# Scatters issued fewer units behind their gathers in two passes of a graph network kernel

### What is the reference?

```python
h = relu(layernorm(x))                                   # layer 0: two SAGE convolutions
h = mean_aggr(h[src], dst) @ Wl1.T + bl1 + h @ Wr1.T
h = relu(h)
h = mean_aggr(h[src], dst) @ Wl2.T + bl2 + h @ Wr2.T
x = x + h
h = relu(layernorm(x))                                   # layer 1: gated messages
edge_input = concatenate([h[src], edge_attr])
messages = gelu(edge_input @ mW1 + mb1) @ mW2 + mb2
gates = sigmoid(gelu(edge_input @ gW1 + gb1) @ gW2 + gb2)
aggregated = segment_sum(messages * gates, dst)
update = gelu(concatenate([h, aggregated]) @ uW1 + ub1) @ uW2 + ub2
x = x + layernorm(h + update) * ln_g + ln_b
```

### What does the change do?

Two numbers change, both lags of Pool's scatter behind its gather. In pass 2 Pool issues the scatter of unit t-5 after the gather of unit t, where it issued that of unit t-7. In pass 3 it is unit t-8 instead of t-9. All transfers, sizes, buffers and waits stay; only their order on Pool differs.

```diff
@@ second_pass, gpsimd
                     def put(u):
                         ...
                         pool.wait_ge(result, u + 1)
                         scatter(pool, u, second.rearrange("r (h d) -> (r h) d", h=2), half_i,
                                 by_tile(sums[:, u % 4, :]), scattered[u % 4])
 
-                    ticks(UNITS, (0, fetch), (7, put))
+                    ticks(UNITS, (0, fetch), (5, put))
@@ third_pass, gpsimd
                         pool.wait_ge(result, u + 1)
                         scatter(pool, u, third, row_i, by_tile(sums[:, u % 3, :]), scattered[u % 3])
 
-                    ticks(UNITS, (0, fetch), (9, put))
+                    ticks(UNITS, (0, fetch), (8, put))
```

### Where does the old version spend its time?

One profiled execution on the slowest core, in us unless ns is written; L12 is line 12 of the kernel. 1 busy time (PEld: TensorE's weight loads), 2 busy tenths in 40 slices (PEclk: granted clock), 3 DMA queues, 4 the chain that ended last, 5 costly groups with the idle time before them and its releaser, 6 DMA issues. The chain is left out here.

```text
span 2076.4 us, 30521 instructions
## 1 busy us (share of the span) xinstructions
PE 1561.9 (75%) x9094; PEld 1236.5 (60%) x9094; DVE 1131.7 (55%) x4673; ACT 1004.0 (48%) x2550; POOL 1374.6 (66%) x1288
## 2 busy tenths in 40 slices
PE   0567777777748777887674799998899857878785
PEld 0356665666636666675553477777777736656564
DVE  0455556555613222233221688787777528787886
ACT  0355656565622222232220588887787524454454
POOL 0617777777767777777776567777777745555553
PEclk9778878888868888898886799999998978888887
DMA  7996877854429999996662688888777467777773
GB/s 196 243 249 181 219 209 210 217 154 140 113 67 289 280 283 285 309 304 198 209 190 60 207 272 256 272 273 267 257 261 256 152 227 257 250 262 240 256 263 108
DMA packets 371978, 464.19 MB, mean 224 GB/s; under 512 B 258292, under 2 KB 284148, under 8 KB 371752
## 3 DMA queue, kind: packets, MB, share of 16 engines
q1 hardware_dynamic: 327912, 385.10, 61.6%
q0 software_dynamic: 43904, 77.15, 13.2%
HBM read 260.42 MB, written 205.01 MB: 224 GB/s over the span
## 5 line engine op out<-in xcount | busy, mean ns | idle before, releaser
L451 PE MATMUL psum<-ones,ident 128*128 128x512 f32 x468 | 235.2, 646 | 132.6 <-PEq L412 49.4
L477 POOL DMA_INDIRECT work<-in_x,src_i x196 | 195.2, 996 | 111.4 <-issue 111.1
L482 POOL DMA_INDIRECT first<-work,half_i x196 | 196.4, 1002 | 103.5 <-issue 58.5
L477 POOL DMA_INDIRECT work<-second,src_i x196 | 193.0, 985 | 86.2 <-issue 57.6
L721 ACT ACTIVATE work<-work,shift,rstd 128x96 f32<-128x96 f32 (+1 forms) x392 | 150.2, 454 | 195.5 <-DVE shift L690 195.5
L477 POOL DMA_INDIRECT work<-first,src_i x196 | 196.6, 1003 | 70.7 <-issue 58.5
L482 POOL DMA_INDIRECT third<-work,row_i x196 | 197.8, 1009 | 59.9 <-issue 56.5
L482 POOL DMA_INDIRECT second<-work,half_i x196 | 197.6, 1008 | 59.7 <-issue 58.8
L451 PEld LDWEIGHTS psum<-ones,ident 128*128 128x128 f32 x468 | 92.5, 210 | 225.3 <-issue 169.6
L1509 POOL TENSOR_TENSOR rstd<-var_eps,minus_half 128x8 f32<-128x8 f32 x49 | 108.7, 2218 | 176.2 <-DVE var_eps L1552 176.2
L470 DVE SCALAR_TENSOR_TENSOR aggs<-follows,aggs,psum 97x128 f32<-97x128 uint8 x585 | 199.0, 340 | 1.2
(11 more groups left out here) (125 smaller groups left out, 3875.0 us busy)
## 6 DMA issues: line engine op xcount, KB each, us to landing
work<-in_x SPq DMA_DIRECT2D x96, 384.0 KB
work<-first SPq DMA_DIRECT2D x48, 768.0 KB
work<-second SPq DMA_DIRECT2D x48, 768.0 KB
both<-work SPq DMA_DIRECT2D x48, 768.0 KB
same<-both SPq DMA_DIRECT2D x48, 768.0 KB
first<-fill SPq DMA_DIRECT2D x25, 750.0 KB, 10.4
second<-fill SPq DMA_DIRECT2D x25, 750.0 KB
third<-zeros SPq DMA_DIRECT2D x25, 750.0 KB
```

What stands on the lines that cost most here:

```text
L451: nc.tensor.matmul(by_tile(bank(7, 512)), ident[:, :], ones[:, :].rearrange("p (a i) -> p a i", a=1).broadcast_to([P, Q, P]), start=True, ...
L477: pool.indirect_dma_start(to[:, k, :], None, table, at).then_inc(done, 16)
L482: pool.indirect_dma_start(table, at, of[:, k, :], None).then_inc(done, 16)
```

### How fast was the old version?

| | |
|---|---|
| time, median of 3 runs | 2079.59 us (2076.51 to 2081.99) |
| profiled execution: time, span | 2078.01 us, 2076.4 us |
| PE, PEld, DVE, ACT, POOL busy | 75%, 60%, 55%, 48%, 66% of the span |
| pass 2, Pool's first gather to the end of its last scatter | about 621 to 1135 us |
| pass 3, the same | about 1142 to 1671 us |

### What did the forecast say?

The prediction took Pool, issuing indirect transfers, to bound passes 2 and 3. Its stalls of 2.7 + 4 + 3, about 10 us, gave a forecast of 2089 us, range 2081 to 2095.

### What happened to the run time?

About level: a run takes 0.45% more time than it did.

With the new lags the kernel took 2090.82 us (median of 13 runs), the kernel before 2081.00 us beside it: a ratio of 1.0045, 95% interval 1.0030 to 1.0061, so 9 to 10 us slower. (A ratio given here need not be the quotient of the medians beside it.) The profiled execution has a span of 2088.5 us against 2076.4. Pass 1, which did not change, accounts for 2.3 us of that gap (Pool's first gather of pass 2 starts at 623.47 us instead of 621.17). Pass 4 takes 0.3 us more, and the gap between the passes 2 and 3 is 0.7 us shorter. The rest, 10.1 us, belongs to passes 2 and 3.

The account below looks back on a forecast made before the run.

Parts of the forecast that it names:

- the head of pass 2: Pass 2 up to its first scatter: Pool is free at 652.6, the first sum ready at 655.3, a stall of 2.7 us.
- the tail of pass 3: Pass 3 behind its last gather: unit 44's scatter comes up before its sum, up to 5 us of stall, counted as 3.
- the head of pass 3: Pass 3 up to its first scatter: a 7.8 us stall replaces 3.76 us of Pool idling, about 4 us more.
- The step on Pool as the bound: Passes 2 and 3: Pool, issuing 392 indirect transfers in each, bounds them; busy 394 of 514 us and 390 of 529.
- no later scatter of pass 2 would stall: Pass 2 after its first scatter: sums have 8 to 12 us in hand, so no more stalls.
- The way to be not slower: Passes 2 and 3: earlier sums and rarer long Pool transfers take the stalls back, 2079 us; chances faster 0.07, same 0.27.
- VectorE's shorter waits for landed scatters give nothing: VectorE's waits, 44 us in pass 2 and 12 us in pass 3, shrink without gain, since it has slack against Pool.

### Why was the prediction right?

The forecast was 2089 us, about 10 us above before; the kernel took 2090.82 us against 2081.00. The forecast added up stalls of Pool at three places: the head of pass 2 and of pass 3 (up to the first scatter) and the tail of pass 3 (behind the last gather).

**The main cause.** In passes 2 and 3 Pool issues indirect transfers one after another and is what ends each pass: before the change the 392 transfers of pass 2, 394 us in sum, and 119 us of idle time between them, all but 2 us of it the pauses of 0.30 us, made up its 513.4 us. In pass 3 Pool idled 21 us beyond its pauses, 19 of them in the head. A shorter lag takes no work from it. It only brings a scatter closer to the moment at which its sum is ready, and at the ends of a pass the sum was not ready: Pool's idle time grew by 3.8 us in the head of pass 2, 3.7 us in the head of pass 3 and 6.8 us in the tail of pass 3 (net, in the profiled execution). With the new lags at the ends of the passes alone the kernel took 2089.23 us; with them in the middle alone it took 2078.36 us, both against 2079.50.

**The step on Pool as the bound** held. The Trainium skill says, in "DMA: Bandwidth & Descriptors", section "SWDGE vs HWDGE vs iDMA", that GpSimd itself computes the descriptors of such transfers before a DMA engine moves a byte. The trace fits that: each indirect transfer of these passes holds Pool for 0.94 us or more, and Pool goes on to the next one long before VectorE can use the rows (3.1 us after the last gather of pass 3 was issued, in the kernel before). That it is descriptors that fill this time, no run shows.

**The head of pass 2**, forecast as a stall of 2.7 us, was 3.8 us: the last gather ahead of the first scatter ended at 654.2 us and the first sum was ready at 657.5, and Pool started the scatter 0.8 us after that, which the forecast had left out. That no later scatter of pass 2 would stall held as well, but with less to spare than the 8 to 12 us of the forecast: in the kernel after the later sums of that pass were ready 10 to 17 us ahead in the middle and as little as 0.6 us ahead in the tail. With pass 2 changed alone the kernel took 2080.89 us against 2079.50, which is not told from no change.

**The head of pass 3**, forecast as about 4 us, was 3.7 us. The stall at the first scatter itself cost 5.1 us more than the idle time it replaced (8.6 against 3.5); shorter idle times at three gathers ahead of it gave 1.4 us back, which the forecast did not have. With the head of pass 3 changed alone the kernel took 2083.35 us against 2080.64 (ratio 1.0018, interval 1.0003 to 1.0033), about 4 us by the ratio.

**The tail of pass 3** is the term that was mis-sized: I counted 3 us, and the stalls were 6.8 us. The forecast said "up to 5 us" and then cut it without a row to rest on. The trace of the kernel before gives it directly. These are Pool's last gather of pass 3, VectorE's start on it, and the scatter of unit 44, whose sum is ready at 1645.45:

```profile
1618.73 0.95 POOL L477 DMA_INDIRECT work<-second,src_i  x1 [0.30 <-issue]
...
1622.77 0.56 DVE L1150 TENSOR_TENSOR work<-work 128x384 f32<-128x384 f32 x1 [0.52 <-DMA work<-second,src_i]
...
1646.19 0.96 POOL L482 DMA_INDIRECT third<-work,row_i  x1 [0.30 <-issue]
```

VectorE's program has a fixed order too: it takes up the rows of the last unit, 48, before it finishes the sums of units 42 to 44. From the end of the last gather to the sum of unit 44 the kernel before needs 25.8 us (1619.68 to 1645.45); the scatters of five units, 39 to 43, at 5.1 us each fill 25.5 of them. With one unit fewer only 20.4 are filled, so at least 5.4 us of stall were to be had from the trace of before. In the kernel after, the stalls were 3.7 us before unit 43's scatter and 3.1 us before unit 44's. The remainder came with the landing of the last gather: VectorE could start on it 4.9 us after Pool's last issue (1630.28 to 1635.14), where it had been 3.1 us; from there to the sum of unit 44 the chain took 22.5 us against 22.7. The Trainium skill puts the fixed cost of a transfer issued by GpSimd at about 2.0 us ("DMA: Bandwidth & Descriptors", section "Anatomy of one DMA — SWDGE (gpsimd) path"); here 3.1 and 4.9 us were measured beside the row traffic. These stretches are not quite the page's quantity: they begin only when the issue has ended, and they hold the moving of the rows; the account above goes by them. With the tail of pass 3 changed alone the kernel took 2085.25 us against 2080.64, with the same two stalls. In two other profiled executions with the new lag in that tail, one with pass 3 changed alone and one with the ends of both passes changed alone, its stalls came to 8.3 and 9.6 us.

**What made the sum come out close** although one term was twice its forecast: the stalls came to 14.3 us, and 4.1 us came back because Pool's transfers in the two passes were shorter in sum. In other runs of almost the same order that sum lay between 1.2 us below and 4.2 us above that of before in pass 3, so no run shows this to be a gain of the change: with pass 3 changed alone, where the transfers were 1.2 us longer, the kernel took 2089.37 us against 2079.50. That the sum came out within 1 us of the measured difference is therefore luck in part; that Pool's stalls at the ends make it is not.

**The way to be not slower**, that sums come earlier once VectorE waits less for scatters, hardly came about where it mattered: the first sum of pass 2 was ready 29.2 us after its gather, against 29.4 before, the first of pass 3 63.1 us against 64.5.

**That VectorE's shorter waits for landed scatters give nothing** held. They went from 43.7 us to none in pass 2 and from 11.8 to 2.1 us in pass 3, and instead, in pass 2, its waits for gathers went from 155 to 366 us; with 296 us of them, and Pool's order unchanged at the ends, the kernel took 2078.36 us against 2079.50. VectorE's waits changed place there, and the end of the pass did not move with them.

### What carries over to other kernels?

Where one engine with a fixed order is the bound, look for idle time in its own timeline first: a reordering of its work alone can gain no more than what stands there. Check the ends of the pipeline apart from its middle, since a lag that has about 10 us of reserve in the steady stretch can have none while the pipeline fills and drains: compare the time from the last producer's issue to each result with the issue work that is left to cover it. A lag may then be short in the middle and long at the ends, but here that was worth nothing, because the middle had no idle time to win.

### What did the runs show that I had not expected?

The same transfer does not always take Pool the same time: most take 0.94 to 1.00 us, single ones in these passes up to 1.77 us. In sum pass 3's 392 transfers held Pool between 388.1 and 395.2 us over the runs, a spread of 7 us from one profiled execution to another, as large as both stalls in the tail of pass 3 together. What makes them longer was not tried.
